# One more x buffer, and the x load moved to the head of SyncE's loop in an 8-core layernorm, recurrence and ternary-FFN kernel

## What was changed

The load of tile c+5 moves from the end of SyncE's round c to its head, ahead of both transposes. The x buffers go from 10 to 11, and the load waits for the tile stored into the output 11 tiles before (`sVOUT >= t - 10`).

```diff
-        xbuf = [S(f"xb{i}", [128, DM], F32) for i in range(10)]
+        xbuf = [S(f"xb{i}", [128, DM], F32) for i in range(11)]
...
             for c in range(-4, nt + 4):
+                t = c + 5
+                if 5 <= t < nt:
+                    if t >= 11:
+                        sp.wait_ge(sVOUT, t - 10)
+                    sp.dma_start(out=xbuf[t % 11][:], in_=x_hbm[t * 128:(t + 1) * 128, :]).then_inc(sLDa[t % 11], 16)
                 t = c + 2
                 if 0 <= t < nt:
                     sp.wait_ge(sXNB, t + 1)
...
                                  transpose=True).then_inc(sTXQa[t % 2], 16)
-                t = c + 5
-                if 5 <= t < nt:
-                    if t >= 10:
-                        sp.wait_ge(sVOUT, t - 9)
-                    sp.dma_start(out=xbuf[t % 10][:], in_=x_hbm[t * 128:(t + 1) * 128, :]).then_inc(sLDa[t % 10], 16)
```

More of the change, by code:

```diff
@@ L135, in build_nc @@
         psO3 = psO3x[0]
-        sLDa = [SEM(f"sLD{i}") for i in range(10)]
+        sLDa = [SEM(f"sLD{i}") for i in range(11)]
         sWS = SEM("sWS"); sWG = SEM("sWG"); sC160 = SEM("sC160")
@@ L231, in _ @@
                     g.wait_ge(sO3S, w2 + 1)
-                    g.wait_ge(sLDa[w2 % 10], 16 * (w2 // 10 + 1))
+                    g.wait_ge(sLDa[w2 % 11], 16 * (w2 // 11 + 1))
                     if w2 >= 2:
@@ L235, in _ @@
                     gs.tensor_tensor(t4buf[:], t3buf[:], o3s[w2 % 2][:], ALU.mult)
-                    gs.tensor_tensor(obuf[w2 % 2][:], xbuf[w2 % 10][:], t4buf[:], ALU.add, _inc=(sVOUT, w2 + 1))
+                    gs.tensor_tensor(obuf[w2 % 2][:], xbuf[w2 % 11][:], t4buf[:], ALU.add, _inc=(sVOUT, w2 + 1))
                     g.wait_ge(sVOUT, w2 + 1)
@@ L330, in _ @@
                 if 0 <= v4 < nt:
-                    ac.wait_ge(sLDa[v4 % 10], 16 * (v4 // 10 + 1))
-                    ac.activation(dump_a[:], xbuf[v4 % 10][:], AF.Square,
+                    ac.wait_ge(sLDa[v4 % 11], 16 * (v4 // 11 + 1))
+                    ac.activation(dump_a[:], xbuf[v4 % 11][:], AF.Square,
                                   accum_out=sumsq[v4 % 2][:], _inc=(sSQ, v4 + 1))
@@ L343, in _ @@
                     ac.wait_ge(sNMRS, v + 1)
-                    ac.activation(xnbf[v % 8][:], xbuf[v % 10][:], AF.Identity,
+                    ac.activation(xnbf[v % 8][:], xbuf[v % 11][:], AF.Identity,
                                   bias=nmrs[v % 2][:], scale=rs[v % 2][:], _inc=(sXNB, v + 1))
@@ L408, in _ @@
                 if 0 <= v4 < nt:
-                    dv.wait_ge(sLDa[v4 % 10], 16 * (v4 // 10 + 1))
-                    dv.tensor_reduce(xsum[v4 % 2][:], xbuf[v4 % 10][:], AX.X, ALU.add)
+                    dv.wait_ge(sLDa[v4 % 11], 16 * (v4 // 11 + 1))
+                    dv.tensor_reduce(xsum[v4 % 2][:], xbuf[v4 % 11][:], AX.X, ALU.add)
                     dv.wait_ge(sSQ, v4 + 1)
```

## The computation

```python
xn = layernorm(x)                               # rows of 1024, x is (2, 16384, 1024)
B = xn @ W2 + b2;  C = xn @ W3 + b3             # 16 wide each
delta = softplus(xn @ W1 + b1)
s = delta * xn * sum_n(B[n] * C[n])             # y of the recurrent block
xh = xn @ H                                     # Hadamard, 1024 x 1024
scale = max|xh| / 7;  xq = round(xh / scale) * scale
g = silu(xq @ ternary(weight).T)
out = x + s * g
```

## The kernel as it stood

| | before |
|---|---|
| time, median of 2 runs | 557.42 us (556.52 to 558.31) |
| the profiled execution: its time, and the span of its slowest core | 555.95 us, 554.4 us |
| spans of the 8 cores | 545.0 to 554.4 us |
| PE / DVE / ACT / POOL busy | 67% / 59% / 62% / 58% of the span |
| chain that ended last, by its largest parts | ACT 30%, DMA 23% (of it the load of x 20%), POOL 12%, issue 12%, DVE 12%, SyncE's queue 7% |
| idle of ACT before the square of x, ended by the load of x | 53.9 us |
| idle of POOL before its product t4b, ended by DVE's t3b | 92.7 us in 32 tiles |

### Profiler output for the unedited kernel

How to read it: one execution, slowest core, us unless ns; L and a number is a source line. 1 busy time by engine, 2 the same in 40 slices (tenths; PEclk the granted TensorE clock), 3 DMA queues, 4 the chain that set the end, 5 groups by cost and what they waited for, 6 DMA issues and landing times.

```text
span 554.4 us, 7193 instructions; the slowest of 8 cores (545.0 to 554.4 us)
## 1 busy us (share of the span) xinstructions
PE 373.5 (67%) x1696; PEld 154.2 (28%) x1696; DVE 328.9 (59%) x600; ACT 344.6 (62%) x393; POOL 322.9 (58%) x215
## 2 busy tenths in 40 slices
PE   0032253968888888888888888888878889865200
PEld 0011122423333333333333333333323334321000
DVE  1428883525678587685866767675776784534220
ACT  1602325467777877868777777777777788665220
POOL 5000340112666766767677666767667767776773
PEclk9996575978888888888888888888978889996755
DMA  7992312234444444444444444444444423233010
GB/s 140 238 222 76 113 21 57 39 77 67 117 119 118 116 112 119 116 130 119 124 115 115 115 115 114 115 115 114 115 114 115 114 76 96 63 72 95 38 76 38
DMA packets 80973, 57.78 MB, mean 104 GB/s; under 512 B 70435, under 2 KB 70564, under 8 KB 80932
## 3 DMA queue, kind: packets, MB, share of 16 engines
q1 hardware_dynamic: 72916, 34.19, 27.4%
q0 software_dynamic: 8016, 23.14, 13.2%
HBM read 25.93 MB, written 16.78 MB: 77 GB/s over the span
## 4 chain that ended last, share of the span: by engine, by line
ACT 30%; DMA 23%; POOL 12%; issue 12%; DVE 12%; SPq 7%; PE 2%; ACTq 1%; DVEq 0%; POOLq 0%
DMA xb<-x 20%; SPq L186 6%; ACT xqm L33 6%; ACT xnb L33 6%; ACT xqb L33 5%; ACT del L33 5%; ACT esb L33 5%; POOL t4b L33 4%; POOL ob L33 4%; POOL t1b L33 3%; DMA xnT<-xnb 3%; DVE tbf L33 3%; DVE t3b L33 2%; DVE absum L33 2%; DVE cst L33 1%
## 5 line engine op out<-in xcount | busy, mean ns | idle before, releaser
L33 POOL TENSOR_TENSOR t4b<-t3b,o3s 128x1024 f32<-128x1024 f32 x32 | 75.3, 2352 | 92.7 <-DVE t3b L33 92.7
L312 PE MATMUL psXH<-Hs,uT 128*128 128x512 bf16 x128 | 68.4, 535 | 55.7 <-ACT xqm L33 53.6
L289 PE MATMUL psO<-ternT,xqT 128*128 128x512 bf16 x256 | 99.9, 390 | 8.8 <-DMA xqT<-xqb 8.6
L268 PE MATMUL psZ<-W1c,xnT 128*128 128x512 bf16 x256 | 105.2, 411 | 0.5 <-DVE bcw L33 0.5
L269 PE MATMUL psZ<-W1c,xnT 128*128 128x512 bf16 x256 | 102.8, 401 | 0.0
L290 PE MATMUL psO<-ternT,xqT 128*128 128x512 bf16 x256 | 99.5, 389 | 0.0
L33 POOL TENSOR_TENSOR ob<-xb,t4b 128x1024 f32<-128x1024 f32 x32 | 75.2, 2348 | 4.6
L33 POOL TENSOR_TENSOR t1b<-del,s 128x1024 f32<-128x1024 bf16 x32 | 68.5, 2139 | 6.1 <-ACT s L33 2.3
L314 PE MATMUL psXH<-Hs,vT 128*128 128x512 bf16 x128 | 70.3, 549 | 0.0
L33 ACT ACTIVATE dumpa<-xb 128x1024 bf16<-128x1024 f32 x32 | 33.9, 1058 | 54.2 <-DMA xb<-x 53.9
L33 POOL TENSOR_TENSOR uT<-xnT 128x512 bf16<-128x512 bf16 x32 | 37.2, 1163 | 43.6 <-DMA xnT<-xnb 42.7
(11 more groups left out here) (53 smaller groups left out, 571.6 us busy)
## 6 DMA issues: line engine op xcount, KB each, us to landing
xb<-x SPq DMA_DIRECT2D x32, 512.0 KB, 4.1
out<-ob POOLq DMA_DIRECT2D x32, 512.0 KB, 3.3
wfst<-wf POOLq DMA_DIRECT2D x8, 512.0 KB, 3.6
W1c<-w POOLq DMA_DIRECT2D x8, 256.0 KB, 18.3
Hs<-hpk SPq DMA_DIRECT2D x1, 512.0 KB
xnT<-xnb SPq DMA_TRANSPOSE x32, 3.4
xqT<-xqb SPq DMA_TRANSPOSE x32, 3.1
W23s<-w POOLq DMA_DIRECT2D x1, 64.0 KB, 3.4
```

The lines of the kernel that those rows point to most:

```text
L33: inst = fn(*a, **kw)
L268: pe.matmul(psZ1[:, 0:512], lh, W1c[ic][:, 0:512], start=(ic == 0), stop=False)
L289: pe.matmul(ps[:, 0:512], lh, ternT[:, ic * DM:ic * DM + 512], start=(ic == 0), stop=(ic == KC - 1))
L312: pe.matmul(psXH[:, 0:512], uT2[t % 4][:, ic * 128:(ic + 1) * 128], Hs[:, ic * 512:(ic + 1) * 512], start=(ic == 0), stop=(ic == 3))
```

## A guess before measuring

The prediction took a 13.44 us loop through the x load to bound the middle, then GpSimd's 12.70 us round. Saving 0.9 us in each of 24 rounds, 21 us, gave 536 us, range 529 to 546 us.

## Timing with the edit

New time over old: 0.9499, so faster.

The kernel after takes 529.23 us, median of 11 runs (527.96 to 531.32), against 556.82 us, median of 10 runs of the kernel before (554.54 to 561.08). The ratio is 0.9499 with a 95% interval of 0.9475 to 0.9522, so the kernel is faster by 5.0%, or 27.6 us.

What follows compares the result with a forecast made beforehand.

Steps and rivals of the forecast that it cites:

- The mechanism: SyncE's x load: issued a round earlier in unchanged cyclic order, it opens the 13.44 us loop without new transfer collisions.
- The sum: Whole kernel: 24 rounds with loads in the loop, 0.9 us saved in each, 21 us in all, giving 536 us.
- The next bound: GpSimd's work with VectorE's t3b in between, read from the last quarter: no round shorter than 12.70 us.
- the saving per round: Rounds of issues 7 to 31: from 13.71 us to about 12.8 us, 0.9 us off each of 24.
- the time before 109 us: Weight preparation at the start of the kernel: claimed to stay as it was, with no saving.
- The tail: End of the kernel: claimed to stay as it was, with no saving.
- The way to the other side: VectorE late with t3b for its own reasons: rounds 13.6 to 13.8 us, 555 to 560 us; within 2% given 0.11.

## Review

### Why the prediction was right in its mechanism and too small in its gain

**The main cause.** Before, the load of the next tile of x stood in SyncE's queue behind the wait for ScalarE's rounded tile, and ScalarE opened its next round with that very tile. That closed a loop of ScalarE work, the transpose's issue and the load's flight, 13.6 us a round in the mean, with 53.9 us of ScalarE waiting. Moving the load ahead of that wait opened the loop, and the kernel fell from 556.82 to 529.23 us, by 27.6 us. With the load put back at the end of the round and the eleventh buffer kept, the kernel took 555.3 us against 555.25 us for the kernel before; with the load moved and ten buffers, 530.95 us. The place is the cause, the buffer is not.

**The mechanism was right.** The prediction said that SyncE's cyclic order stays as it is, so that no transfer newly collides, and that only the lead grows. The flights did get longer, at the median from 4.1 to 4.7 us for the load, which cost nothing that shows, as the last load was issued 15.2 us ahead of its use. With the load put between the two transposes, the order does change and that lead is 8.1 us, and the kernel took 528.95 us all the same. So the order and a full round of lead did not matter. No lead between the 4.7 us of before and the 7.6 us that ten buffers leave was tried. One reading was off: the 53.9 us of waits in 28 rounds, 1.9 us each, held three waits of the start-up and one of 7.42 us in the filling pipeline; the 24 others were 1.7 us on average. The sum did not use it.

**The next bound was right.** It was read from the last quarter of the trace before, where no loads are in the chain: GpSimd's round of 12.70 us with VectorE's t3b in it. After, the rounds are 12.7 us. With one of GpSimd's products, 2.5 us a round, taken out, the rounds of the kernel after fell from 12.77 to 12.23 us and the kernel went to 499.78 us, while the kernel before, with the same product taken out, kept its rounds of 13.6 us. So GpSimd bound after and not before.

**The step that failed was the saving per round, taken as one size for all rounds.** The prediction counted 24 rounds, from the load issued at 108.95 us on, and took 0.9 us off each: from 13.71 us down to GpSimd's 12.70 us, below which no round could go, and a little back for a late VectorE. It gave 536 us, with a range from 529 to 546 us; the measured 529.23 us lies at the very bottom of it. The first round counted was one of the filling pipeline, and there this floor did not hold: GpSimd had no tile to finish yet. ScalarE had stood 7.42 us in it for the load issued at 108.95 us, four times as long as in a steady round. From one rounded tile to the next, this round fell from 15.38 to 9.81 us, by 5.6 us where the sum had 0.9. Tile 0 was finished at 134.88 us after and at 139.99 us before, 5.1 us that the sum lacked. With only the loads of tiles 5 to 7 moved to the head, of which tile 7's is the one that ScalarE had waited for, the kernel took 551.0 us against 555.25 us, 2.3 to 5.6 us less, so this one wait was worth about as much as five of the steady rounds. That the time before 109 us stays was right: the rounded tile that opens the round came at 106.84 us before and at 108.32 us after.

**The rest of the sum came out, in part by luck.** Behind tile 0 the 26 rounds, from one finished tile to the next on the slowest core, fell by 0.84 us each, 21.8 us in all, where the prediction had 24 rounds of 0.9 us (21.6 us; its text says 21). Two rounds more at a little less each give the same. The rounds were held 1.7 us in all above 12.70 us, 1.5 us of that in the first, where VectorE was late, as the prediction had allowed. The tail stayed at 50.3 us, as it had said.

**The way to the other side did not come.** It said that VectorE would come late with t3b for reasons of its own, and that rounds would stay at 13.6 us or more. VectorE was late before, in 15 of 26 rounds, with its product t3b, for which GpSimd waits. In 14 of them its small product prod (128x16) had come while GpSimd's product t1b, the input of t3b, was running and lasted up to t1b's end, so that t3b started 1.75 us behind t1b and not 0.25 us. With the load in time, prod ran earlier in the round, and VectorE waited for GpSimd in all of the 22 rounds between 150 and 430 us. The lateness went with the late load; the traces show it in all those rounds, but no run took the hold itself away.

### What to carry to other kernels

In this kernel the cost of a transfer in a pipelined loop was set by what stood before it in its queue, not by its flight. Look in the queue's program for loads that come behind a wait for work of the same round, and in the trace for a chain in which the same load returns once a round; moving it ahead of the wait took no engine's work and no further buffer here (530.95 us with ten), and a lead of 8.1 us was as good as one of 15.2 us. A stretch of the old trace in which that load is absent, such as the last quarter here, shows the next bound, and with it the size of the gain in the steady rounds. Count the waits of the filling pipeline one by one: the longest here was four times a steady one, since the engine had less to do behind it, and the bound of the steady rounds did not limit what it gave back.

### What the runs showed of the hardware

VectorE instructions on tiny tiles took up to 15 times their usual length when they had two tensor inputs in SBUF and fell into a GpSimd instruction. VectorE's cc (128x1) took 0.16 us in one round of the kernel before and 2.33 us in the one ahead of it, where GpSimd's ob was running; both ended at 305.8 us. The reductions and the one-input operations beside them kept their length. The Trainium skill, page SBUF — State Buffer, section "Who interferes with whom", states this as an exclusive lock: a VectorE instruction with two SBUF inputs and a GpSimd instruction that reads SBUF share ports, and the one that comes second waits for the whole of the first. The trace agrees: cc ends within 0.02 us of ob, and in 14 rounds of before prod (128x16, 0.18 us when free) took 0.47 to 2.14 us and ended within 0.04 us of GpSimd's t1b. Those 14 are among the 15 rounds of 14.2 us or more, and the other 11 took 12.7 us. That the hold is what parts the two lengths is read from the traces and was not tried by itself.

The granted clock of TensorE between 150 and 430 us, from the windows of the two kernels (window, length, busy us of PE, PEld, DVE, ACT and POOL with instructions in brackets, granted clock, DMA share, GB/s), before and then after:

```profile
150.00:430.00 280.00, 237.16 (x1050) 95.90 (x1049) 197.25 (x348) 214.42 (x247) 200.35 (x123) 0.87 0.45 116
```

```profile
150.00:430.00 280.00, 225.87 (x1107) 97.56 (x1127) 191.15 (x375) 231.11 (x265) 215.13 (x133) 0.95 0.49 121
```

It rose from 0.87 to 0.95 of full speed with the shorter rounds, so TensorE did more matmuls in less busy time. It was 0.87 again in the run with the buffer alone, and 0.95 with the load between the transposes. TensorE holds 6% of the chain of the kernel after and is not in its steady round of 12.7 us, which GpSimd and VectorE fill, so this is counted as a consequence and not as a cause. That was argued from the traces and not tried by itself.

A transpose issued by SyncE took 1.2 us of its queue at the least. With the load at the head of the round and ten buffers, where load and transpose were issued 2 to 4 us ahead of it, the transpose of the quantized tile took up to 3.5 us, in one case 3.1 us when it came 2.3 us behind a transpose and 2.9 us behind a load. In the kernel after it took up to 2.2 us. No run tells which of the transfers ahead of it this comes from.
